# A two-layer transformer block on eight cores: half of one attention's slots copied through DRAM, the convolution moved ahead of the ring, and half of the expert weights loaded later

## The chip, the cores and the metric

The kernel runs on the 8 cores of one Trainium2 chip. Each core computes the output of 256 of the 2 x 1024 rows; four cores share one batch entry, and each of the four repeats the work that needs all 1024 rows. Nothing is exchanged between cores. The time is that of the slowest core, in device microseconds, and a run is summed up by the median of several executions. PE is TensorE, DVE VectorE, ACT ScalarE, POOL GpSimd, SP SyncE, which issues all the DMAs.

## The reference, cut to what matters

```python
xn = layernorm(x)                                          # x: (2, 1024, 128)
x = x + L0_attn(xn, ...) + L0_ffn(xn, ...)                 # gated causal attention; a gated MLP
xn = layernorm(x)
x = x + L1_attn(xn, ...) + L1_ffn(xn, ...)

# L1_ffn: attention with 16 heads of 8, float32, then 8 experts of which each row takes 2
q, k, v = (split_heads(xn @ W) for W in (Wq, Wk, Wv))
ctx = softmax(q @ k.T / sqrt(8)) @ v
out1 = layernorm(xn + ctx @ Wo + bo) * ln1_g + ln1_b
acc = sum(gate[e] * (gelu(out1 @ We1[e] + be1[e]) @ We2[e] + be2[e]) for e in top2)
# L1_attn: a depthwise convolution over the rows, then attention with 16 heads of 8 in bfloat16
xs = conv(xn); xs = xs + xs @ pe_w.T
q, k, v = heads((xs @ qkv_w.T)).astype(bfloat16)
o = softmax(q @ k.T / sqrt(8)) @ v @ out_w.T
```

## The kernel before

The work is one straight program for each engine, written out by hand, with semaphores between them. Layer 0 takes up to about 140 us. What this document is about comes behind it, in three stretches.

**The end of layer 0 and the split.** The last MLP product of layer 0 (`m2`, block 1, helper `last`, L845) goes to PE as four quarters of 128 rows; VectorE adds each to the residual (`last_rows`, L490) and the layer 1 norm follows. `normed_turned` (L1007) turns the normed rows for TensorE, block 0 ahead of `m2` of block 1. Float32 queries and keys of the expert attention are cut into three bfloat16 parts by `split_rest` (L625 to L627), once for each block of 512 keys and once for the core's 256 queries. `convolve` (L634 to L638, three instructions for each block) makes the convolved rows of L1_attn.

**The slots.** A product of two float32 numbers is six products of their parts, so each head takes 48 rows (6 products x 8) of an operand, and a pair of heads lies in one slot of 128 partitions. `fill_slots` makes them: for `("k", s, u)` three matmuls of 512 columns with a 0/1 matrix (`sel_k`, L1048) copy the keys' parts of block s into the rows of pair u, and ScalarE moves the result from PSUM to `kslot[0]` (L1492); for `("q", 0, g)` six matmuls of 256 columns (`sel_q`, L1056) and two moves (L1498) serve two pairs. The list `SLOTS` has 20 of them, in the order in which PE and ScalarE go through it. Three stand ahead of the ring, `FILLS` puts twelve between the ring's first items and `RING_FILLS` puts the last five behind the first five steps.

**The ring.** Both attentions of layer 1 go through it, in 64 steps of 128 keys for 4 heads: groups 0 to 3 are the expert attention, 4 to 7 L1_attn. For each group the row maxima are found first, ahead of use: PE scores 128 queries against all 1024 keys into two PSUM banks (`peak_scores`, L1125), VectorE reduces them (`find_peak`, L667), and two such pairs of banks are used in turn, so PE may be two ahead of VectorE. When a group's 8 maxima are there, GpSimd cuts them into three parts (`split`, L1674 to L1678), PE turns them (`turn_maxima`, L1132, an item of the same two-deep ring), VectorE copies them (L674) and SP sends them into the query slots (`m_t`, L1773), where they become three more rows of the product. A step then has, on PE, the scores of the next step (`key_scores`, L1147), one or two peaks, and `sums` (L1160), which weighs the values; ScalarE takes the exponentials (L1542). `RING_START` is eight peaks, turn 0 and three more peaks; `RING_STEPS` says which steps have two peaks (`TWO_PEAKS`: 0, 1, 3, 7, 12, ...). `beside` hangs other work on steps: the five fills at steps 0 to 4, then the products of the convolved rows, all through PSUM bank 6: `conv_keys` at 5 and 6 (L1078), `conv_values` at 7 and 8 (L1090), `conv_queries` at 9 (L1100). SP stores their bfloat16 results to DRAM and loads them back by heads into `kslot[1]` and `qslot[1]` (`store_conv`, `load_conv`).

GpSimd sets the value tiles of the second attention to one (`clear_values`, a memset at L1649) behind the first split. SP loads half of the expert weights when layer 0 is done with their place and the other half (whose place the 0/1 matrices and hidden layers take until then) behind the maxima of group 1.

```python
for item in RING_START:                 # VectorE, before
    if item == ("turn", 0):
        convolve(1)
    ring_work(*item)
```

## Time and profile before

| | |
|---|---|
| median of 3 runs | 313.66 us (312.48 to 313.82) |
| the profiled execution's own time | 313.35 us |
| its span on the slowest core | 311.6 us (the cores: 308.9 to 311.6) |
| busy share of the span | PE 92%, DVE 62%, ACT 63%, POOL 18% |
| the chain that ended last, by engine | PE 74%, DVE 11%, ACT 8%, issue 3% |
| DMA | 13.67 MB, mean 44 GB/s |

The span runs from the first to the last instruction of the slowest core; what the execution's time has beyond it is launch and end. The chain is followed backwards from the last instruction: at each step to what released it, or to the instruction before it on its engine. A piece of PE in it means that PE went from one piece of work to the next without a wait, so there its time is the sum of what is given to it.

### The profile page before, as it was taken

The numbers are of one execution on the slowest core, as the hardware profiler recorded it, in microseconds if no ns is written. First come the engines' busy times: TensorE is split into PE (matmuls) and PEld (weight loads), VectorE is DVE, ScalarE is ACT, GpSimd is POOL, SyncE is SP. The second block draws the span as 40 slices with busy tenths as digits, with TensorE's granted clock in tenths as the row PEclk, the third lists the DMA queues.
The fourth block names the chain that finished last, engine by engine and source line by source line (L and its number), as shares of the span: only waits on it lengthen the run. The fifth ranks groups of instructions, "written<-read, shape, count | busy, mean of one in ns | idle before, by whom it ended". The sixth has DMA issues, their size and how long they took to land.

```text
span 311.6 us, 4775 instructions; the slowest of 8 cores (308.9 to 311.6 us)
## 1 busy us (share of the span) xinstructions
PE 287.9 (92%) x1756; PEld 163.4 (52%) x1756; DVE 192.7 (62%) x360; ACT 196.8 (63%) x365; POOL 57.4 (18%) x95
## 2 busy tenths in 40 slices
PE   6999989989999997988797899999999899989993
PEld 2455544555455455857542444533444444449993
DVE  3868993988425110546797776488888994514215
ACT  2479875775635636344574667576768799985452
POOL 0071060030007104210006864101101102000000
PEclk9999999999999999999998999999999999999998
DMA  6984111000002000071000005410100000000000
GB/s 158 322 251 80 61 29 72 0 2 0 0 0 103 0 0 1 2 221 51 0 0 1 3 0 166 150 14 11 23 5 1 2 1 3 0 2 0 3 0 17
DMA packets 11367, 13.67 MB, mean 44 GB/s; under 512 B 5192, under 2 KB 8272, under 8 KB 10960
## 3 DMA queue, kind: packets, MB, share of 16 engines
q1 hardware_dynamic: 11344, 13.37, 15.2%
q8 instruction: 14, 0.23, 0.3%
q14 instruction: 9, 0.07, 0.1%
HBM read 12.86 MB, written 0.46 MB: 43 GB/s over the span
## 4 chain that ended last, share of the span: by engine, by line
PE 74%; DVE 11%; ACT 8%; issue 3%; DMA 1%; POOL 1%; ACTq 0%; DVEq 0%; POOLq 0%
PE ps L836 17%; PE ps L1125 7%; PE ps L1147 6%; DVE neg_m L667 6%; PE ps L1160 6%; ACT qk L1542 5%; PE ps L1224 5%; PE ps L829 5%; PE ps L845 5%; PE ps L1274 4%; PE ps L977 3%; PE ps L955 2%; PE ps L881 2%; PE ps L1048 2%; DMA big<-in_L_attn_x 1%
## 5 line engine op out<-in xcount | busy, mean ns | idle before, releaser
L667 DVE TENSOR_REDUCE neg_m<-ps 128x1 f32<-128x1024 f32 x64 | 76.2, 1222 | 19.1 <-PE ps L1125 18.9
L1542 ACT ACTIVATE qk<-ps 128x512 f32<-128x512 f32 (+1 forms) x128 | 72.5, 600 | 15.5 <-PE ps L1147 15.1
L836 PE MATMUL ps<-we,wf 128*128 128x512 f32 x128 | 57.5, 595 | 1.3 <-ACT we L1334 1.2
L836 PEld LDWEIGHTS ps<-we,wf 128*128 128x128 f32 x128 | 23.4, 190 | 27.3 <-issue 26.3
L1300 ACT ACT_TABLE_LOAD x23 | 29.5, 1283 | 1.1 <-PEq L1862 0.7
L1147 PE MATMUL ps<-qslot,kslot 128*128 128x256 bf16 x128 | 24.4, 274 | 0.8 <-issue 0.8
L1147 PE MATMUL ps<-qk,kslot 128*128 128x256 bf16 x128 | 23.0, 275 | 0.4
L1147 PEld LDWEIGHTS ps<-qslot,kslot 128*128 128x128 bf16 x128 | 10.6, 97 | 19.5 <-ACT qk L1542 7.0
L1125 PE MATMUL ps<-kslot,qslot 128*128 128x512 bf16 x64 | 19.5, 390 | 1.1 <-ACT kslot L1492 0.9
L1160 PE MATMUL ps<-qk,wf 128*32 128x256 f32 x256 | 20.5, 391 | 0.0
L1581 ACT ACTIVATE qk<-ps,cols 128x256 f32<-128x256 f32 x32 | 12.9, 473 | 11.7 <-PE ps L1224 11.7
L1125 PE MATMUL ps<-kslot,qk 128*128 128x512 bf16 x64 | 19.1, 380 | 1.2 <-DVE neg_m L667 1.1
L1674 POOL CAST m_split<-neg_m 128x8 bf16<-128x8 f32 x8 | 1.7, 215 | 88.9 <-DVE neg_m L667 88.9
L829 PE MATMUL ps<-big,wf 128*128 128x512 f32 x32 | 15.3, 604 | 2.3 <-issue 2.0
L1224 PE MATMUL ps<-stage_t,we 128*128 128x256 f32 x64 | 16.4, 389 | 0.0
L581 DVE TENSOR_REDUCE nm<-ps 128x1 f32<-128x128 f32 (+7 forms) x8 | 6.1, 758 | 16.3 <-PE ps L957 16.2
L1492 ACT ACTIVATE kslot<-ps,cst 128x512 bf16<-128x512 f32 x16 | 11.0, 687 | 8.2 <-PE ps L1048 8.0
L792 DVE SCALAR_TENSOR_TENSOR stage<-ps,gates,stage 128x128 f32<-128x128 f32 x14 | 4.3, 346 | 19.0 <-PE ps L1274 19.0
L1274 PEld LDWEIGHTS ps<-we,qk 128*128 128x128 f32 x128 | 15.3, 192 | 0.3
L1274 PE MATMUL ps<-we,qk 128*128 128x128 f32 x128 | 15.4, 275 | 0.0
L1147 PEld LDWEIGHTS ps<-qk,kslot 128*128 128x128 bf16 x128 | 9.7, 98 | 10.5 <-ACT qk L1542 5.1
L1048 PE MATMUL ps<-big,we 128*128 128x512 bf16 x48 | 13.5, 393 | 0.7 <-DVE big L627 0.6
(239 smaller groups left out, 461.7 us busy)
## 6 DMA issues: line engine op xcount, KB each, us to landing
we<-in_L_ffn_We SPq DMA_DIRECT2D x2, 1024.0 KB, 7.4
wf<-in_wf SPq DMA_DIRECT2D x1, 1280.0 KB, 20.2
rot<-in_rot SPq DMA_DIRECT2D x1, 1024.0 KB, 12.0
wf<-in_wf SPq DMA_DIRECT2D x1, 1024.0 KB, 14.2
w<-in_w SPq DMA_DIRECT2D x1, 960.0 KB, 9.5
we<-in_sel_k SPq DMA_DIRECT2D x1, 768.0 KB, 4.9
we<-in_sel_q SPq DMA_DIRECT2D x1, 768.0 KB, 5.8
w<-in_w SPq DMA_DIRECT2D x1, 580.0 KB, 15.3
```

Source lines behind the costliest of these rows:

```text
L667: v.tensor_reduce(neg_m[:, g % 2, at:at + 1], pair, AX.X, ALU.max, negate=True).then_inc(S["ring_free"], 1)
L829: ins = mm(ps[:, b, :], wf[:, WF[w] + fc * P:WF[w] + (fc + 1) * P], xn_t[:, blk(n)], start=True, stop=True)
L836: ins = mm(ps[:, bank, :], wf[:, at:at + P], src[:, blk(fc)], start=fc == 0, stop=fc == FC - 1)
L845: ins = mm(ps[:, other if other and j % 2 else bank, tile(j)], src[:, fc * BLK + j * P:fc * BLK + (j + 1) * P], weights[:, fc * D:(fc + 1) ...
L1048: ins = mm(ps[:, bank, :], sel_k[:, at:at + P], k_parts[:, part, blk(s)], start=part == 0, stop=part == PARTS - 1)
L1125: ins = mm(ps[:, bank + f, :], qslot[a][:, own_slot(h), tile(qt)], kslot[a][:, h // 2, blk(f)], start=True, stop=True)
L1147: ins = mm(ps[:, score_bank(n), pair * OWN:(pair + 1) * OWN], kslot[a][:, h // 2, tile(s)], qslot[a][:, own_slot(h), :], start=True, stop= ...
L1160: ins = mm(ps[VW * i:VW * (i + 1), 7, 0:OWN], va[a][:, s, GH * (g % GROUPS) + i, :], probs_of(a, step, (i % 2) * 2 * OWN + (i // 2) * OWN, ...
L1224: ins = mm(ps[:, 2 * (e % 2) + half, m * OWN:(m + 1) * OWN], we1[:, at:at + P], o1_t, start=True, stop=True)
L1274: ins = mm(ps[:, bank, tile(j)], qk[:, e % 2, fc * OWN + j * P:fc * OWN + (j + 1) * P], we2[:, at:at + D], start=fc == 0, stop=fc == FC - 1)
L1300: nc.scalar.add_instruction(mybir.InstLoadActFuncSet(name=nc.get_next_instruction_name(), act_func_set_id=TABLES[name], ins=[], outs=[]))
L1542: fn(probs_of(a, step, par * 2 * OWN, 2 * OWN), ps[:, score_bank(n), :], ACT.Exp, scale=HEAD_SCALE[a]).then_inc(S["probs_done"], 1)
```

## The change

1. Of the expert attention's slots only the first half (pairs 0 to 3, heads 0 to 7, groups 0 and 1) is still made by matmuls: `SLOTS` has 10 entries, all before the ring's first step. `sel_k` and `sel_q` have half their size.
2. The other half (heads 8 to 15) goes through DRAM: `store_parts` writes the parts of those heads, six times each, 18 DMAs in all, and `load_parts` reads them back with four DMAs into the slots. Peak 16, the first of group 2, waits for `p_loaded`. GpSimd sets that half of `kslot[0]` to ones at the start.
3. `convolve` stands behind the split of its block, ahead of the ring, and the products of the convolved rows stand between the items of `RING_START` (`CONV_AT`), in place of fills. Steps 0 to 9 have nothing beside them any more.
4. The memset of the second attention's values stands ahead of the first split, right behind the second `inverse_root` of the norms.
5. The turning of block 0's normed rows stands in the middle of the last `m2`, ahead of its third quarter.
6. SP's queue has a new order: the 18 stores and 4 loads, the maxima of group 0, the first half of the expert weights, the maxima of group 1, the convolved rows and `load_conv(0)`, the maxima of group 2, `load_conv(1)`, the second half of the expert weights, the maxima of group 3.

```diff
+SLOTS = [("k", 0, 0), ("q", 0, 0), ("k", 1, 0), ("k", 0, 1), ("k", 1, 1),
+         ("q", 0, 1), ("k", 0, 2), ("k", 1, 2), ("k", 0, 3), ("k", 1, 3)]
+SLOTS_OF = [3, 10]
+FILLED = PAIRS // 2
-FILLS = (1, 1, 1, 1, 1, 1, 1, 3, 0, 1, 1, 0)
+FILLS = (1, 1, 0, 1, 0, 1, 1, 2, 0, 0, 0, 0)
+CONV_AT = {2: ("keys", 0), 4: ("keys", 1), 7: ("values", 0), 9: ("values", 1), 10: ("queries", 0)}
...
             split_rest(0, 0, "k_hi_kept", ps[:, 1, :], k_parts, blk(0), "k_parts_kept")
+            convolve(0)
             split_rest(0, 1, "q_hi_kept", ps[:, 0, OWN:2 * OWN], q_parts, slice(0, OWN), "q_parts_kept")
             split_rest(1, 0, "k_hi_kept", ps[:, 1, :], k_parts, blk(1), "k_parts_kept")
-            convolve(0)
+            convolve(1)
...
                 for j in range(BT):
+                    if other and j == 2:
+                        normed_turned(0)
...
-                    else:
+                    elif g < len(SLOTS_OF):
                         pe.wait_ge(S["slots_kept"], SLOTS_OF[g])
+                    else:
+                        pe.wait_ge(p_loaded, 16 * 4)
...
+            g.memset(words(kslot[0][:, FILLED:PAIRS, :]), two_ones).then_inc(S["slots_set"], 1)
...
             inverse_root(0, "l_var", 1, EPS0, "l_rs")
-            def clear_values():
-                pool.wait_ge(S["av_ready"], KT)
-                g.memset(va[1], 1.0).then_inc(S["values_set"], 1)
+            pool.wait_ge(S["av_ready"], KT)
+            g.memset(va[1], 1.0).then_inc(S["values_set"], 1)
...
+            def store_parts(dram, side, parts, ready, n, at):
+                sp.wait_ge(S[ready], n)
+                by_product = dram.rearrange("(h m j) t -> m h j t", h=HEADS // 2, j=HD)
+                for m, pair in enumerate(PRODUCTS):
+                    sp.dma_start(by_product[m][:, :, at], parts[P // 2:P, pair[side], at]).then_inc(p_stored, 16)
+            def load_parts():
+                sp.wait_ge(S["slots_set"], 3)
+                sp.wait_ge(p_stored, 16 * 3 * N_PRODUCTS)
+                by_parity = lambda dram: dram.rearrange("(u p r) t -> p r u t", u=PAIRS - FILLED, p=2)
+                for par in range(2):
+                    rows = slice(64 * par, 64 * par + MROW)
+                    sp.dma_start(kslot[0][rows, FILLED:PAIRS, :], by_parity(kp_dram)[par]).then_inc(p_loaded, 16)
+                    sp.dma_start(qslot[0][rows, par * PAIRS + FILLED:(par + 1) * PAIRS, :], by_parity(qp_dram)[par]
+                                 ).then_inc(p_loaded, 16)
...
-            sp.wait_ge(S["y_ready"], BLOCKS)
-            load_first_layers(half)
-            load_second_layers(0)
...
-                if g == 1:
+                if g == 0:
                     sp.wait_ge(S["slots_kept"], len(SLOTS))
                     load_first_layers(0)
                     load_second_layers(half)
+                elif g == 1:
                     store_conv()
+                    load_conv(0)
                 elif g == 2:
-                    load_conv(0)
                     load_conv(1)
+                    sp.wait_ge(S["y_ready"], BLOCKS)
+                    load_first_layers(half)
+                    load_second_layers(0)
```

Three places of the order. **PE, from the seventh peak of the ring's start to the first key scores.** L1125 are peaks, L1048 and L1056 fills, L1132 the turned maxima, L1147 key scores; of the change L1129 are peaks, L1053 fills, L1092 the convolved values, L1136 the turned maxima, L1102 the convolved queries, L1151 key scores. Before:

```order
L1125 MATMUL ps<-kslot,qslot 128x512 x2
L1048 MATMUL ps<-big,we 128x512 x9
L1132 MATMUL ps<-ident_b,m_split 24x128
L1125 MATMUL ps<-kslot,qslot 128x512 x2
L1048 MATMUL ps<-big,we 128x512 x3
L1125 MATMUL ps<-kslot,qslot 128x512 x2
L1056 MATMUL ps<-big,we 128x256 x6
L1125 MATMUL ps<-kslot,qslot 128x512 x2
L1147 MATMUL ps<-qslot,kslot 128x256 x4
```

With the change:

```order
L1129 MATMUL ps<-kslot,qslot 128x512 x2
L1053 MATMUL ps<-big,we 128x512 x6
L1092 MATMUL ps<-w,big 64x64 x16
L1136 MATMUL ps<-ident_b,m_split 24x128
L1129 MATMUL ps<-kslot,qslot 128x512 x2
L1092 MATMUL ps<-w,big 64x64 x16
L1129 MATMUL ps<-kslot,qslot 128x512 x2
L1102 MATMUL ps<-big,rot 128x256 x4
L1129 MATMUL ps<-kslot,qslot 128x512 x2
L1151 MATMUL ps<-qslot,kslot 128x256 x4
```

Between the turned maxima and the first key scores two fills have gone, and the second half of the values and the queries have come.

**PE, two steps of the ring (steps 1 and 2).** L1160 are the sums of step 0, and in the change L1164. Before:

```order
L1160 MATMUL ps<-qk,wf 32x256 x4
L1048 MATMUL ps<-big,we 128x512 x3
L1147 MATMUL ps<-qslot,kslot 128x256 x2
L1125 MATMUL ps<-kslot,qslot 128x512 x2
L1147 MATMUL ps<-qslot,kslot 128x256 x2
L1125 MATMUL ps<-kslot,qslot 128x512 x2
L1160 MATMUL ps<-qk,wf 32x256 x4
L1048 MATMUL ps<-big,we 128x512 x3
```

With the change:

```order
L1164 MATMUL ps<-qk,wf 32x256 x4
L1151 MATMUL ps<-qslot,kslot 128x256 x2
L1129 MATMUL ps<-kslot,qslot 128x512 x2
L1151 MATMUL ps<-qslot,kslot 128x256 x2
L1129 MATMUL ps<-kslot,qslot 128x512 x2
L1164 MATMUL ps<-qk,wf 32x256 x4
L1151 MATMUL ps<-qslot,kslot 128x256 x2
```

The three matmuls of a fill stood between the sums of a step and the key scores of the next; nothing stands there now, and the same holds for steps 2 to 9.

**SP, behind the loads of the 0/1 matrices.** `m_t` are turned maxima, `We` the expert weights. Before:

```order
L1701 DMA we<-in_sel_k 128x1536
L1701 DMA we<-in_sel_q 128x1536
L1701 DMA we<-in_L_ffn_We 128x4x512
L1701 DMA we<-in_L_ffn_We 128x16x128
L1773 DMA qslot<-m_t 3x4x128 x4
L1701 DMA we<-in_L_ffn_We 128x4x512
L1701 DMA we<-in_L_ffn_We 128x16x128
L1753 DMA kb_dram<-big 128x1024
L1755 DMA qb_dram<-big 128x256
```

With the change:

```order
L1715 DMA we<-in_sel_k 128x768 [waits h1_ready]
L1715 DMA we<-in_sel_q 128x768 [waits h1_ready]
L1783 DMA kp_dram<-big 8x8x512 [waits k_parts_kept]
L1783 DMA kp_dram<-big 8x8x512 x5
L1783 DMA qp_dram<-big 8x8x256 [waits q_parts_kept]
L1783 DMA qp_dram<-big 8x8x256 x5
L1783 DMA kp_dram<-big 8x8x512 [waits k_parts_kept]
L1783 DMA kp_dram<-big 8x8x512 x5
L1792 DMA kslot<-kp_dram 48x4x1024 [waits p_stored,slots_set]
L1793 DMA qslot<-qp_dram 48x4x256
L1792 DMA kslot<-kp_dram 48x4x1024
L1793 DMA qslot<-qp_dram 48x4x256
```

22 DMAs have come ahead of the first turned maxima, two of 1 MB have gone from there; behind these rows the expert weights and the convolved rows follow as item 6 says.

## Rows read from the trace of the kernel before

**Rows 1.** Chain of waits, 155 to 205 us: start us, us, what

```profile
156.36 9.16 DVE neg_m L667 x8
...
166.03 0.73 POOL m_rest L1675
...
167.60 0.20 POOL m_rest L1677
...
168.12 0.23 PE ps L1132
...
175.48 0.57 PE ps L1160 x8
...
178.68 0.75 PE ps L1048 x3
...
185.27 0.43 PE ps L1160 x8
...
185.70 0.76 PE ps L1056 x6
...
187.90 1.06 PE ps L1078 x2
...
193.32 1.08 PE ps L1090 x32
...
198.57 1.93 PE ps L1100 x8
...
201.36 0.57 PE ps L1160 x8
```

**Rows 2.** Chain of waits, 205 to 262 us, three neighbouring steps

```profile
218.71 0.57 PE ps L1160 x8
...
220.25 0.57 PE ps L1160 x8
...
222.23 0.57 PE ps L1160 x8
```

**Rows 3.** Windows of one us: PE, PEld, DVE, ACT, POOL busy, PE clock, DMA share, GB/s

```profile
170.00:171.00 1.00, 1.00 (x5) 0.39 (x4) 0.18 (x2) 0.69 (x1) 1.00 (x1) 0.50 0.03 6
```

**Rows 4.** Timeline, 130 to 160 us: start us, us, engine, line, what [idle before <-releaser]

```profile
139.29 1.12 DVE L394 TENSOR_SCALAR stage<-big,mv,rs 128x128 f32<-128x128 f32 x4 [1.56 <-POOL rs L1612]
...
140.46 0.66 PE L1007 MATMUL ps<-cst,stage 128*128 128x128 f32 x4 [1.41 <-DVE stage L394]
...
150.84 0.43 DVE L625 TENSOR_TENSOR stage<-ps,big 128x256 f32<-128x256 f32 x1 [1.79 <-ACT big L1511]
...
153.76 0.48 DVE L634 TENSOR_SCALAR big<-big,cols 128x512 f32<-128x512 f32 x1
...
155.66 0.59 PE L1125 MATMUL ps<-kslot,qslot 128*128 128x512 bf16 x2 [0.87 <-ACT kslot L1492]
```

**Rows 5.** Timeline, 155 to 180 us, SyncE's issue and one memset of GpSimd

```profile
168.12 3.51 POOL L1649 MEMSET big<- 128x4096 bf16 x1
...
168.62 1.66 SPq L1773 DMA_DIRECT2D qslot<-m_t  x2
```

**Rows 6.** Timeline of SyncE, the store of the convolved queries

```profile
200.94 0.33 SPq L1755 DMA_DIRECT2D qb_dram<-big  x1
```

**Rows 7.** DMA issues, the longer list: what, engine, count, KB each, us to landing

```profile
we<-in_L_ffn_We SPq DMA_DIRECT2D x2, 1024.0 KB, 7.4
...
qb_dram<-big SPq DMA_DIRECT2D x1, 64.0 KB, 1.5
```

**Rows 8.** Timeline, 62 to 68 us: GpSimd and VectorE

```profile
63.96 1.26 POOL L1624 TENSOR_TENSOR big<-big 128x512 f32<-128x512 f32 x1 [19.22 <-DVE big L531]
...
63.98 1.78 DVE L534 TENSOR_TENSOR big<-big 128x512 f32<-128x512 f32 x1
```

**Rows 9.** Timeline, 96.7 to 97.3 us: GpSimd and VectorE

```profile
96.80 0.62 POOL L1636 TENSOR_SCALAR rot<-w,cst 128x128 f32<-128x128 f32 x1
...
96.91 0.60 DVE L394 TENSOR_SCALAR stage<-big,mv,rs 128x128 f32<-128x128 f32 x2 [1.33 <-POOL rs L1612]
```

More of the change, by code:

```diff
@@ L56 @@
 FIRST_SLOTS = 3
-SLOTS = [("k", 0, 0), ("q", 0, 0), ("k", 1, 0), ("k", 0, 1), ("k", 1, 1)]
-for _g in range(1, GROUPS):
-    SLOTS += [("k", s, u) for u in (2 * _g, 2 * _g + 1) for s in range(2)] + [("q", 0, _g)]
-SLOTS_OF = [3, 10, 15, 20]
+SLOTS = [("k", 0, 0), ("q", 0, 0), ("k", 1, 0), ("k", 0, 1), ("k", 1, 1),
+         ("q", 0, 1), ("k", 0, 2), ("k", 1, 2), ("k", 0, 3), ("k", 1, 3)]
+SLOTS_OF = [3, 10]
 FIRST_PAIRS = 5
-RING_FILLS = 5
+FILLED = PAIRS // 2
 AHEAD = 11
-FILLS = (1, 1, 1, 1, 1, 1, 1, 3, 0, 1, 1, 0)
-UNFILLED = len(SLOTS) - RING_FILLS
+FILLS = (1, 1, 0, 1, 0, 1, 1, 2, 0, 0, 0, 0)
+CONV_AT = {2: ("keys", 0), 4: ("keys", 1), 7: ("values", 0), 9: ("values", 1), 10: ("queries", 0)}
 TWO_PEAKS = (0, 1, 3, 7, 12, 17, 22, 27)
@@ L281, in build @@
         x3_own, xb_own, x1_own = (r[10][:, n * OWN:(n + 1) * OWN] for n in range(3))
-        sel_k, sel_q = (a.bitcast(BF16) for a in (hid0[0][:, 0:PARTS * PAIRS * P // 2], hid0[1][:, 0:PARTS * PAIRS * P // 2]))
+        sel_k, sel_q = (a.bitcast(BF16) for a in (hid0[0][:, 0:PARTS * FILLED * P // 2], hid0[1][:, 0:PARTS * FILLED * P // 2]))
         own_wq = sb("own_wq", [P, CHUNKS * P])[:, :]
@@ L768, in _ @@
             for item in RING_START:
-                if item == ("turn", 0):
-                    convolve(1)
                 ring_work(*item)
@@ L1046, in fill_slots @@
                         for part in range(PARTS):
-                            at = (part * PAIRS + u) * P
+                            at = (part * FILLED + u) * P
                             ins = mm(ps[:, bank, :], sel_k[:, at:at + P], k_parts[:, part, blk(s)], start=part == 0,
@@ L1054, in fill_slots @@
                             for part in range(PARTS):
-                                at = (part * PAIRS + 2 * u + m) * P
+                                at = (part * FILLED + 2 * u + m) * P
                                 ins = mm(ps[:, bank, m * OWN:(m + 1) * OWN], sel_q[:, at:at + P], q_parts[:, part, :],
@@ L1058, in fill_slots @@
                     ins.then_inc(S["slots_ready"], 1)
-            for u in [*TAIL[0], *TAIL[1]]:
-                unit(*u)
-            normed_turned(0)
-            for u in TAIL[2]:
-                unit(*u)
+            for units in TAIL:
+                for u in units:
+                    unit(*u)
             keys_values(0)
@@ L1202, in gated_bias @@
                 ins.then_inc(S["bias_psum"], 1)
-            steps = (*((n, lambda n=n: fill_slots(UNFILLED + n, UNFILLED + n + 1)) for n in range(RING_FILLS)),
-                     (5, lambda: conv_keys(0)), (6, lambda: conv_keys(1)), (7, lambda: conv_values(0)),
-                     (8, lambda: conv_values(1)), (9, conv_queries), (36, lambda: gather(0)), (39, lambda: project(0, "o", "wo_ready")),
+            steps = ((36, lambda: gather(0)), (39, lambda: project(0, "o", "wo_ready")),
                      (49, turn_out1), (51, route), (58, turn_gates), (60, gated_bias),
@@ L1239, in _ @@
                 filled += FILLS[i]
+                if i in CONV_AT:
+                    kind, half = CONV_AT[i]
+                    if kind == "keys":
+                        conv_keys(half)
+                    elif kind == "values":
+                        conv_values(half)
+                    else:
+                        conv_queries()
             pe.wait_ge(S["lv_kept"], 2)
-            pe.wait_ge(S["slots_kept"], UNFILLED)
+            pe.wait_ge(S["slots_kept"], len(SLOTS))
             for par in range(2):
@@ L1531, in conv_queries @@
                 fn(q_b, ps[:, 6, 0:OWN], ACT.Copy).then_inc(S["bq_kept"], 1)
+            filled = FIRST_SLOTS
+            for i in range(len(RING_START)):
+                fill_slots(filled, filled + FILLS[i])
+                filled += FILLS[i]
+                if i in CONV_AT:
+                    kind, part = CONV_AT[i]
+                    if kind == "keys":
+                        conv_keys(part)
+                    elif kind == "values":
+                        conv_values(part)
+                    else:
+                        conv_queries()
             def exps(g, s):
@@ L1555, in route_exp @@
                 fn(dst, src, ACT.Exp).then_inc(S["route_exp"], 1)
-            beside = {**{n: lambda n=n: fill_slots(UNFILLED + n, UNFILLED + n + 1) for n in range(RING_FILLS)},
-                      5: lambda: conv_keys(0), 6: lambda: conv_keys(1), 7: lambda: conv_values(0),
-                      8: lambda: conv_values(1), 9: conv_queries,
-                      53: lambda: route_exp(1, tk[:, 2, :], tk[:, 0, :]),
+            beside = {53: lambda: route_exp(1, tk[:, 2, :], tk[:, 0, :]),
                       56: lambda: route_exp(2, tk[:, 10, 0:OT], tk[:, 9, 0:OT])}
@@ L1765, in load_conv @@
                                  ).then_inc(slots_loaded[g], 16)
+            def store_parts(dram, side, parts, ready, n, at):
[12 more added lines that the diff above has]
+                                 ).then_inc(p_loaded, 16)
+            store_parts(kp_dram, 1, k_parts, "k_parts_kept", 1, blk(0))
+            store_parts(qp_dram, 0, q_parts, "q_parts_kept", 1, slice(0, OWN))
+            store_parts(kp_dram, 1, k_parts, "k_parts_kept", 2, blk(1))
+            load_parts()
             for g in range(ALL_G):
@@ L1823, in selections @@
 def selections(side):
-    ones = np.zeros((P, PARTS, PAIRS, P), np.uint16)
+    ones = np.zeros((P, PARTS, FILLED, P), np.uint16)
     for m, parts in enumerate(PRODUCTS):
-        for head in range(HEADS):
+        for head in range(2 * FILLED):
             u, par = divmod(head, 2)
```

14 lines of the change are left out of this document (7 added, 7 removed).

## The prediction

> **What bounds the kernel now.** I read the page's shares first (TensorE 92%), then the chain of waits, because a busy share says nothing about stages, and then the timeline around the places where the chain changes engine. In the stretch that the change touches the chain has two faces. From the first peak to the turned maxima of group 0 it lies on VectorE and GpSimd: eight reduces without a gap, 9.16 us, then the split, then at 168.12 the turn [rows 1]. From the sums of step 0 (175.48) to those of step 10 (201.36) it is TensorE without a wait, 25.88 us, and the fills and convolved products stand in it as pieces of their own [rows 1]. So in these ten steps each matmul that goes is time that goes, as long as no other engine comes up from behind. What a step costs with nothing beside it is seen later: 1.54 us with one peak, 1.98 with two [rows 2].
>
> **The change part by part.** All times are of the profiled execution, 313.35 us (span 311.6). The runs' median is 0.31 above it.
>
> *Ahead of the ring.* Block 0's four transposes now stand inside the last MLP product. TensorE waited 1.41 us for them and needed 0.5 more before the product could start [rows 4]. The wait has a second cause that stays (the last gelu), so the gain lies between 0 and 1.4; I take 0.5, the transposes' own place. Against it, `convolve(0)` now stands before the queries' split. VectorE waited 1.79 us there [rows 4]; the convolution takes three instructions of 512 columns, of which the first took 0.48 [rows 4]; with two more of about 0.75 it is 2.0, so it sticks out by some 0.2 and delays the split by that. `convolve(1)` then takes the place that `convolve(0)` had, ahead of the first reduce, at the same length. First peak at 155.3 instead of 155.66 [rows 4]. The longer memset chain of GpSimd at the start and the smaller loads of the 0/1 matrices have nothing waiting for them; I cost them at nothing.
>
> *First peak to sums of step 0.* VectorE's eight reduces stay the bound: a peak on TensorE is 0.43, a fill 0.75, together about the 1.15 of a reduce. In two of the gaps a convolved-keys product of 1.06 [rows 1] stands in a fill's place, which sticks out by about 0.2 each: 155.3 + 0.7 + 9.16 + 0.35 puts the last reduce's end at 165.5, where it was. Then the split. Before, `convolve(1)` ran beside it, and a step of the split that takes 0.20 alone took 0.73 [rows 1]; the five steps took 2.5. With VectorE idle I take 1.3, five of about 0.25. TensorE has two fills and the first half of the values ahead of the turn and is done at about the same moment, so the turn comes at 167.0, 1.1 earlier. Behind it: three peaks (1.3), the second half of the values (1.08), the queries (1.93 [rows 1]) and two handovers through ScalarE that TensorE has to wait for (an estimate, 0.25 each): key scores at 171.8. Before, this piece ran partly at half clock: TensorE stood still for the 1.9 us before the turn, and the granted clock was 0.50, that is 1.2 GHz, in the stretch behind [rows 3]. With a gap of some tenths I take the full clock. The turned maxima are copied at 167.3; before, SP issued at 168.62 [rows 5] and the bytes moved between 170 and 171 [rows 3], 2.4 us later at most, so they land at 169.7 and are not what is waited for, if SP is free (below). Sums of step 0 at 174.2 instead of 175.48.
>
> *Steps 0 to 4: VectorE.* Four fills of 0.75 go here [rows 1], but these five steps hold eight peaks, and a reduce, 1.15 in the row of eight [rows 1], gets no shorter with other work around it; I take 1.2. Reduce 10 starts at 172.0; the turn of group 1, which the two-deep ring lets through only when reduce 17 is done, comes after eight of them, at 181.6, and the sums of step 4 right behind it, at 181.8 instead of 185.27 [rows 1]. So 3.5 us are won by now; by TensorE alone it would be 4.3.
>
> *Steps 5 to 10: TensorE.* Here the fill of step 4 (0.76), two keys (1.06 each), two values (1.08 each) and the queries (1.93) go [rows 1], 6.97 us. What is left is five steps of 1.54 and one of 1.98 [rows 2], 9.7, and 0.35 while VectorE copies the turned maxima: sums of step 10 at 191.8 instead of 201.36, **9.5 us earlier**. Behind step 10 the order on TensorE, VectorE and ScalarE is the old one, so I let the gain stay to the end.
>
> *DMA and SP.* The 18 stores start when the first keys' parts are there, 150.84 less the 1.79 of idle time [rows 4] and less the half us won, so 148.5, and each costs SP what a store costs it, 0.33 and some hundredths to the next [rows 6]: 6 to 7 us of issue spread over three arrivals, the last six from about 153.6. 64 KB landed in 1.5 us [rows 7]. So the last lands near 158; the four loads, just under 1 MB together, are no more than a load of 1 MB at 7.4 us [rows 7]: there by 167. Peak 16 asks at 178. Group 0's maxima are queued behind them on SP and issue at 167.3. The 2 MB of weights behind those are issued by 171 and land by 181, before group 1's maxima go out at 183; those have half a us to spare before the key scores of step 8. I put 0.4 for that and 0.1 for a memset (first rival). The weights' second half comes behind `load_conv(1)`, near 199; group 3's maxima behind it have five steps, 7.7 us, until they are needed, and the weights are used long behind those. I cost both at nothing.
>
> *Sum:* 9.5 less 0.5 is 9.0. 313.35 - 9.0 = 304.35, and with the median's 0.31 above the profiled run **304.7 us**.
>
> **The rivals.**
>
> *The moved memset holds VectorE up.* The memset of 3.51 us [rows 5] now starts when the block 0 norm's root is written, 139.2, a tenth before VectorE's four rescales (L394) that block 0's turning and the chain wait for. The trace has both answers for two such engines: a VectorE product that started 0.02 us behind a GpSimd product took 1.78 instead of about 0.7, as if it had waited for the other's end [rows 8]; the very same rescales, started 0.11 behind a GpSimd rescale, took 0.30 each [rows 9] against 0.28 here [rows 4]. I take the second, since it is the same instruction, and so 0.1. If the memset wins, the rescales start at its end, 142.7, and are done at 143.8 instead of 140.4; TensorE has two quarters of the product done near 141.7 and waits some 2.2 us before it can turn. That is lost, and 1.5 more if the clock falls as it did behind the 1.9 us gap (some three us at half speed): 306.9 to 308.4, say **307.7**. The Trainium skill ("SBUF — State Buffer", section "Who interferes with whom") states this rival as the rule: VectorE's rescales and copies in a two-port mode and GpSimd share a port pair, the one that issues first keeps it for the whole instruction, and the other fully blocks. By that rule the time would be the rival's; [rows 8] agree with it, [rows 9] don't show it.
>
> *The two-deep ring makes TensorE and VectorE wait for each other.* In steps 0 to 4 I let VectorE run without gaps. If it idles 0.35 at each of eight reduces, because TensorE scores a peak only in its place between key scores and sums, 2.8 us of the 3.5 go: **307.5**. For it: in the steps as they are VectorE often waits for scores. Against it: they come late there because TensorE is behind, which it then isn't.
>
> *SP's queue makes it slower.* All of the ring's first key scores hang on group 0's maxima, and these are now behind 18 stores, a wait for their landing, and four loads. If the queue takes them one at a time, each store costs its landing, 18 x 1.5 us [rows 7] from 148.5 to 175.5, the loads another 6, and the maxima land at 184: 12.2 later than the 171.8 at which I need them, more than the 9.0 won: **316.9**. It turns to a loss when they land behind 180.8. Half of it, stores landing near 169, costs 3 to 4: 308. Against it: a store's issue took SP 0.33 us, not its landing [rows 6].
>
> *The change doesn't do what it says* would be slots through DRAM that come too late for peak 16; that has 11 us to spare and is part of the rival above.
>
> **How the numbers follow.** The forecast has 0.52, the memset 0.24, the ring 0.13, the late maxima without a loss 0.06, the loss 0.05. The forecast's own range is 302.1 (no handovers or allowances, TensorE alone the bound in steps 0 to 4) to 306; with the memset and the ring the range is **302.1 to 308.9**. A measurement of this kernel can tell 0.5%, 1.6 us, from no change. Faster: 0.92; the same 0.03 (part of the late maxima); slower 0.05.
>
> **What would show it.** Right: steps 1 to 10 take 17 to 18 us instead of 25.88; no chain piece of fills or convolved products behind the first key scores; a split of 1.3 us; the clock at 1.00 around the turn; TensorE waits for VectorE in steps 1 to 5. Wrong: rescales of over 0.3 us each near 139; key scores of step 0 that wait for a DMA; a new wait at step 8 or 24 for turned maxima, at step 3 for slots. The prediction fails if the sums of step 10 are less than 7 us earlier, or if the part behind step 10 gets longer.

## The result, and the profile after

The changed kernel took **305.24 us** in the median, the kernel before in the same session 313.03; the ratio is 0.9748, with a 95% interval of 0.9735 to 0.9761. The profiled execution of the change took 305.71 us, with a span of 303.9 on the slowest core (302.2 to 303.9) and a granted clock of 0.995 to 1.000 on all eight. A few executions of some kernels were disturbed; ratios and intervals leave them out, so for the two kernels with many of them I give the ratio in place of the median.

The page of the profile after: the granted clock in 40 slices, in tenths, and the shares of the chain.

```profile
PEclk9999999999999999999999999999999999999998
...
PE 70%; DVE 16%; ACT 9%; issue 3%; DMA 1%; POOL 1%; ACTq 0%; DVEq 0%; POOLq 0%
```

The clock is near full in every slice. TensorE's share of the chain fell from 74% to 70%, VectorE's rose from 11% to 16%. Two places of the chain matter here. The first is where the prediction went wrong: the timeline of GpSimd, VectorE and TensorE at the end of layer 0.

```profile
139.62 3.51 POOL L1664 MEMSET big<- 128x4096 bf16 x1
...
139.78 4.01 DVE L398 TENSOR_SCALAR stage<-big,mv,rs 128x128 f32<-128x128 f32 x4 [1.56 <-POOL rs L1630]
...
140.36 2.02 PE L850 MATMUL ps<-w,qk 128*128 128x128 f32 x16 [0.82 <-ACT qk L1358]
143.84 0.66 PE L1012 MATMUL ps<-cst,stage 128*128 128x128 f32 x4 [1.46 <-DVE stage L398]
```

The rescales that took 1.12 us [rows 4] take 4.01, and they end 0.7 us behind the memset. TensorE has the first half of its product done and stands still for 1.46 us. The second is the ring, in the chain of waits of the changed kernel:

```profile
158.10 5.81 DVE neg_m L672 x5
163.92 3.50 DVE neg_m L672 x3
...
167.48 0.20 POOL m_split L1689
...
168.75 0.04 issue
168.80 0.23 PE ps L1136
...
171.40 1.99 PE ps L1102 x8
173.39 0.45 PE ps L1129 x2
173.86 1.24 DVE neg_m L672
...
176.19 0.57 PE ps L1164 x8
...
181.14 3.50 DVE neg_m L672 x3
...
185.50 0.57 PE ps L1164 x8
...
193.66 0.57 PE ps L1164 x8
```

L672 are the reduces, L1136 the turn, L1102 the convolved queries, L1164 the sums of steps 0, 5 and 10. The eight reduces stay without a gap (9.3 us against 9.16 [rows 1]), the split takes 1.3 us (167.48 to 168.75) instead of 2.5, and from step 0 to step 10 it is 17.47 us, where it was 25.88 [rows 1]. There is no fill and no convolved product behind the key scores, and in steps 3 and 4 it is VectorE that the chain runs through.

Layer 0, which the change hardly touches, ends at slightly different moments in each profiled execution (the first rescale starts at 139.29 before [rows 4], at 139.78 here). So the stages are compared by their distance from that rescale, each a row's start less 139.29, 139.78, or 139.14 in the kernel E1 below, which differs from the change in the memset's place alone:

| us behind the first rescale | before | forecast | change | E1 |
|---|---|---|---|---|
| first peak | 16.4 | 16.0 | 17.7 | 16.0 |
| end of the eighth reduce | 26.2 | 26.2 | 27.6 | 26.0 |
| turn of group 0 | 28.8 | 27.7 | 29.0 | 27.3 |
| sums of step 0 | 36.2 | 34.9 | 36.4 | 34.7 |
| sums of step 4 | 46.0 | 42.5 | 43.9 | 42.2 |
| sums of step 10 | 62.1 | 52.5 | 53.9 | 52.2 |
| end of the span | 172.3 | 163.3 | 164.1 | 162.5 |

The change is 1.6 to 1.7 us behind E1 in every line from the first peak on, and E1 follows the forecast within 0.4 us down to step 10. From there to the end all three kernels need the same: 110.24 us before and in the change, 110.3 in E1.

### The profile page after: what moved, and what is told of

It is laid out like the page before. It is cut to its first block, busy times and chain, and to the rows that moved or that the text cites. A ratio compares the mean times of both kernels' runs of the same rounds, so it can differ in the third digit from the quotient of the medians.

```text
span 303.9 us, 4703 instructions; the slowest of 8 cores (302.2 to 303.9 us)
## 1 busy us (share of the span) xinstructions
PE 279.9 (92%) x1720; PEld 159.4 (52%) x1720; DVE 195.2 (64%) x360; ACT 190.8 (63%) x353; POOL 57.7 (19%) x96
## 4 chain that ended last, share of the span: by engine, by line
PE 70%; DVE 16%; ACT 9%; issue 3%; DMA 1%; POOL 1%; ACTq 0%; DVEq 0%; POOLq 0%
PE ps L839 17%; DVE neg_m L672 8%; PE ps L1129 7%; PE ps L1151 6%; ACT qk L1562 6%; PE ps L1164 6%; PE ps L1226 5%; PE ps L832 5%; PE ps L1284 4%; PE ps L850 4%; PE ps L982 3%; PE ps L960 3%; PE ps L886 2%; DMA big<-in_L_attn_x 1%; DVE stage L398 1%
## 5 line engine op out<-in xcount | busy, mean ns | idle before, releaser
L1562 ACT ACTIVATE qk<-ps 128x512 f32<-128x512 f32 (+1 forms) x128 | 73.5, 600 | 20.3 <-PE ps L1151 19.6
L672 DVE TENSOR_REDUCE neg_m<-ps 128x1 f32<-128x1024 f32 x64 | 76.0, 1221 | 11.0 <-PE ps L1129 10.6
L839 PEld LDWEIGHTS ps<-we,wf 128*128 128x128 f32 x128 | 23.4, 190 | 27.3 <-issue 26.3
L1151 PE MATMUL ps<-qslot,kslot 128*128 128x256 bf16 x128 | 24.4, 275 | 0.0
L1151 PE MATMUL ps<-qk,kslot 128*128 128x256 bf16 x128 | 23.0, 275 | 0.4
L1129 PE MATMUL ps<-kslot,qslot 128*128 128x512 bf16 x64 | 19.1, 380 | 1.6 <-ACT kslot L1502 0.9
L1151 PEld LDWEIGHTS ps<-qslot,kslot 128*128 128x128 bf16 x128 | 10.1, 97 | 20.0 <-ACT qk L1562 9.9
L1164 PE MATMUL ps<-qk,wf 128*32 128x256 f32 x256 | 20.5, 391 | 0.0
L1129 PE MATMUL ps<-kslot,qk 128*128 128x512 bf16 x64 | 19.1, 380 | 1.2 <-DVE neg_m L672 1.1
L1226 PE MATMUL ps<-stage_t,we 128*128 128x256 f32 x64 | 16.4, 389 | 0.0
L1151 PEld LDWEIGHTS ps<-qk,kslot 128*128 128x128 bf16 x128 | 9.7, 98 | 10.5 <-ACT qk L1562 5.1
L1226 PEld LDWEIGHTS ps<-stage_t,we 128*128 128x128 f32 x64 | 11.2, 190 | 2.0 <-issue 0.4
L398 DVE TENSOR_SCALAR stage<-big,mv,rs 128x128 f32<-128x128 f32 x22 | 9.1, 616 | 4.5 <-POOL rs L1630 4.4
```

The lines of the kernel that those rows point to most:

```text
L672: v.tensor_reduce(neg_m[:, g % 2, at:at + 1], pair, AX.X, ALU.max, negate=True).then_inc(S["ring_free"], 1)
L839: ins = mm(ps[:, bank, :], wf[:, at:at + P], src[:, blk(fc)], start=fc == 0, stop=fc == FC - 1)
L1129: ins = mm(ps[:, bank + f, :], qslot[a][:, own_slot(h), tile(qt)], kslot[a][:, h // 2, blk(f)], start=True, stop=True)
L1151: ins = mm(ps[:, score_bank(n), pair * OWN:(pair + 1) * OWN], kslot[a][:, h // 2, tile(s)], qslot[a][:, own_slot(h), :], start=True, stop= ...
L1164: ins = mm(ps[VW * i:VW * (i + 1), 7, 0:OWN], va[a][:, s, GH * (g % GROUPS) + i, :], probs_of(a, step, (i % 2) * 2 * OWN + (i // 2) * OWN, ...
L1226: ins = mm(ps[:, 2 * (e % 2) + half, m * OWN:(m + 1) * OWN], we1[:, at:at + P], o1_t, start=True, stop=True)
```

## The experiments

My theory after the result: the forecast's steps hold, but for the memset, which keeps VectorE's rescales waiting until it ends. Beside it stood the question how much of the gain is the fills that went, how much the convolution's move, and whether the granted clock has a part in it.

**E1: the memset behind the first reduce.**

```diff
             pool.wait_ge(S["av_ready"], KT)
+            pool.wait_ge(S["ring_free"], 1)
             g.memset(va[1], 1.0).then_inc(S["values_set"], 1)
```

> The changed kernel with GpSimd's 3.51 us memset started behind the first reduce (about 159) instead of at 139.6. Theory (the memset kept VectorE out for its whole length, and reduces don't mind it, as in the kernel before, where a reduce beside the memset took 1.22): the four rescales near 139.8 take about 1.1 us together instead of 4.01; the transposes inside m2 wait for nothing, the last row add stands at about 144.7 instead of 146.3 and the first peak at about 155.8 instead of 157.5; reduces 1.16 to 1.2 each as they are. Time 303.6, 1.6 below the changed kernel's 305.2. Rival A (the rescales were late for another reason): rescales still about 4, 305.2. Rival B (the memset holds the reduces too): the eight reduces take 12 to 13 us instead of 9.3, 307 to 308.

Measured: 303.74 us (0.9695, 0.9678 to 0.9711), 1.50 below the change. Timeline of E1, VectorE and GpSimd:

```profile
139.14 1.11 DVE L398 TENSOR_SCALAR stage<-big,mv,rs 128x128 f32<-128x128 f32 x4 [1.56 <-POOL rs L1630]
...
155.78 9.31 DVE L672 TENSOR_REDUCE neg_m<-ps 128x1 f32<-128x1024 f32 x8 [0.48 <-PE ps L1129]
...
157.12 3.51 POOL L1665 MEMSET big<- 128x4096 bf16 x1 [18.09 <-DVE neg_m L672]
```

The rescales are back at 1.11 us, and the reduces take 9.31 with the memset beside them, as long as the change's 5.81 and 3.50 without it. The theory holds, both rivals fall.

**E2 and E3: the transposes of block 0 back ahead of the last product**, once with the memset where the change has it (E2), once with E1's (E3).

```diff
 def last(bank, src, weights, ready, other=None):
-    if other and j == 2:
-        normed_turned(0)
...
-for units in TAIL:
-    for u in units:
-        unit(*u)
+for u in [*TAIL[0], *TAIL[1]]:
+    unit(*u)
+normed_turned(0)
+for u in TAIL[2]:
+    unit(*u)
```

> The changed kernel with the four transposes of block 0 back ahead of the last m2; the memset stays at 139.6. Theory (the rescales end at 143.8, and the transposes' place inside m2 hid half of that): TensorE now stands still until 143.8 and has the whole product of 3.6 us behind it, so the last row add moves from 146.3 to about 148.1: 307.0; if the clock falls after the gap of over 3 us as it did at the turn in the profile of before, up to 308.5. Rival (the place of the transposes is worth what the prediction gave it, 0.5): 305.7.

> Both edits of the two runs before: memset behind the first reduce, transposes ahead of the last m2. Theory: rescales of 1.1 us in sum, TensorE waits about 1.4 us for them as in [rows 4], last row add at about 145.2, 0.5 behind the run with the memset moved alone: 304.1. So the place of the transposes would be worth 0.5 without the memset and 1.8 with it. Rival (the two edits are independent): the same difference in both pairs.

Measured: E2 309.78 us, E3 304.43. Without the memset in the way the transposes' place is worth 304.43 - 303.74 = 0.69, near the prediction's 0.5; with it 309.78 - 305.24 = 4.54, two and a half times what I expected from the wait alone (307.0), and E2 is 1.3 above even the 308.5 that I gave for a fallen clock. The rival of independent edits falls. E2's timeline of TensorE and its windows (PE, PEld, DVE, ACT, POOL busy, clock, DMA share, GB/s):

```profile
143.14 1.12 PE L1010 MATMUL ps<-cst,stage 128*128 128x128 f32 x4 [4.30 <-DVE stage L398]
```

```profile
142.00:143.00 1.00, 0.00 (x0) 0.00 (x0) 1.00 (x4) 0.00 (x0) 0.44 (x1) 0.60 0.00 0
143.00:144.00 1.00, 0.86 (x4) 0.86 (x5) 0.09 (x1) 0.00 (x0) 0.00 (x0) 0.50 0.00 0
...
148.00:149.00 1.00, 1.00 (x7) 1.00 (x7) 0.48 (x2) 0.00 (x0) 0.00 (x0) 0.50 0.00 0
149.00:150.00 1.00, 1.00 (x10) 1.00 (x10) 0.62 (x3) 0.00 (x0) 0.00 (x0) 0.98 0.00 0
```

TensorE stood still for 4.30 us and then worked at a granted clock of 0.50, that is 1.2 GHz, for some six us; the four transposes took 1.12 instead of 0.66. In the change the first half of the product lies in that hole, the standstill is 1.46 us, and the clock stays at 1.00. So the part of the change that I valued at half a us is what kept the memset's price at 1.5 and not above 5 (309.78 - 304.43 = 5.35).

**E4 and E11: the memset in pieces, and shorter.** In its place, E4 cuts it into eight pieces of 512 columns, E11 writes the same bytes as 2048 words.

```diff
-            g.memset(va[1], 1.0).then_inc(S["values_set"], 1)
+            for n in range(KT):
+                ins = g.memset(va[1][:, n:n + 1], 1.0)
+            ins.then_inc(S["values_set"], 1)
```

```diff
-            g.memset(va[1], 1.0).then_inc(S["values_set"], 1)
+            g.memset(va[1].rearrange("p k h w -> p (k h w)").bitcast(F32), two_ones).then_inc(S["values_set"], 1)
```

> The changed kernel with the one memset of 4096 columns cut into eight of 512 columns, in the same place and order. Whole-instruction theory: the first rescale gets in at the end of a piece (0.44 us each), and the four rescales stand between pieces: the four end at about 141.5 to 142.7 instead of 143.8, and the time is 304 to 305. Rival A (GpSimd keeps VectorE out as long as it has work): four rescales take about 4 us as they are, 305.2. Rival B (once let in, VectorE keeps GpSimd out): the rescales take about 1.5, 303.7, and the pieces have a gap between them.

> The changed kernel with the memset in its place, of the same bytes but written as 2048 32-bit words instead of 4096 16-bit values; another memset of 2048 words took 1.80 us in the profile of the change, half of 3.51. Theory (the rescales wait for the memset's end, whatever its length): the first rescale ends about 1.8 instead of 3.44 us behind its start, the four take about 2.3 instead of 4.01 and are done before TensorE has its first half of the product, so the transposes hardly wait: 303.7 to 304.0. Rival A (the rescales pay for the memset's bytes, not its length): four rescales of about 4, 305.2. Rival B (a short memset does not hold them): 1.1 to 1.2, 303.7; so only the length of the rescales tells this from the theory.

Measured: E4 305.54 us, E11 303.59. GpSimd and VectorE in E4:

```profile
139.09 3.78 POOL L1665 MEMSET big<- 128x512 bf16 x8
...
139.24 4.28 DVE L398 TENSOR_SCALAR stage<-big,mv,rs 128x128 f32<-128x128 f32 x4 [1.56 <-POOL rs L1630]
```

and in E11:

```profile
139.18 1.80 POOL L1664 MEMSET big<- 128x2048 f32 x1
...
139.33 2.30 DVE L398 TENSOR_SCALAR stage<-big,mv,rs 128x128 f32<-128x128 f32 x4 [1.55 <-POOL rs L1630]
```

In both the four rescales end 0.65 us behind the last memset's end (143.52 and 142.87; 141.63 and 140.98). Half the length is half the wait, and eight pieces without a gap hold VectorE as long as one, so cutting it up doesn't help (my expectation for E4 missed, its rival A was right). At 1.80 us the wait is hidden under the first half of TensorE's product.

**E8: the memset behind the rescales**, beside the last row adds (`pool.wait_ge(S["l_n"], 1)` ahead of it).

> The changed kernel with the memset started behind block 0's rescales (about 140.9) instead of ahead of them, so that it lies beside VectorE's last row adds, their statistics and the norm of block 1. Theory (it keeps VectorE out of SBUF whatever VectorE does there): the row adds or their statistics stand still until about 144.4, but the last row add is asked for only at 144.7, so most of it is made up: last row add about 0 to 0.7 us late, 303.7 to 304.5. Rival (it holds back only the rescales' form of instruction): row adds of 0.29 and statistics of 0.29 as without it, 303.7.

Measured: 303.71 us, as E1. Timeline of E8:

```profile
140.76 3.51 POOL L1665 MEMSET big<- 128x4096 bf16 x1 [1.34 <-DVE stage L398]
...
141.29 0.29 DVE L494 TENSOR_TENSOR big<-big,ps 128x128 f32<-128x128 f32 x1 [0.64 <-PE ps L850]
141.61 0.29 DVE L496 BATCH_NORM_STATS2 st<-big 128x6 f32<-128x128 f32 x1
```

The add of a product from PSUM and the statistics take 0.29 each in the middle of the memset. The time, where theory and rival meet at 303.7, can't tell the two apart; these rows can, and the rival was right: the memset doesn't keep out all that VectorE does, and of the forms seen here it held the rescales alone.

**E7 and E12: the convolved products back in the ring**, beside steps 5 to 9; E12 adds matmuls with an unused result (`idle`) where TensorE then stands still.

```diff
-CONV_AT = {2: ("keys", 0), 4: ("keys", 1), 7: ("values", 0), 9: ("values", 1), 10: ("queries", 0)}
+CONV_AT = {}
...
-            steps = ((36,
+            steps = ((5, lambda: conv_keys(0)), (6, lambda: conv_keys(1)), (7, lambda: conv_values(0)),
+                     (8, lambda: conv_values(1)), (9, conv_queries), (36,
```

```diff
                 ring_work(*item)
                 fill_slots(filled, filled + FILLS[i])
                 filled += FILLS[i]
+                idle({7: 6, 9: 4, 10: 4}.get(i, 0))
```

> The changed kernel with the convolved products back beside steps 5 to 9 of the ring; the slots stay as in the change. Theory (in steps 5 to 9 a product costs its whole length, in the ring's start half of them are hidden beside VectorE's reduces): steps 5 to 9 take back 2 x 1.06, 2 x 1.08 and 1.93 us, 6.2 in sum; between the turn and the sums of step 0 the second half of the values, the queries and their handover go, of which VectorE's three reduces leave about 2.0: 305.2 + 4.2 = 309.4. So of the 9.3 us that the change is worth without the memset's cost, 4.2 would be the convolution's move and about 5 the fills that go. Rival A (the move only shifts work from one place of TensorE's chain to another): 305.2 to 306. Rival B (all of it is hidden in the ring's start): 311.4.

> The run with the convolved products back in the ring (about 313), with matmuls of 128x512 whose result is used by nothing where TensorE stood still: six ahead of the turn (1.3 of the 1.7 us), four behind peak 8 and four behind peak 9. Theory (the clock of 0.50 from 170 to 176 us followed TensorE's standing still at the turn; the move of the convolved products filled that hole): the granted clock stays 1.00, the key scores, peaks and sums of step 0 take 2.0 us and not 3.6, the sums of step 0 come 1.3 to 1.8 us earlier, 311.4 or less. Rival (the clock falls for another reason, or the landing of the turned maxima binds anyway): clock 0.50 or sums of step 0 no earlier than 0.3: 313.

Measured: E7 0.9985 of before (0.9970 to 1.0001), that is 312.6 us, nothing left of the gain; E12 310.85. Windows of E7 and of E12 (as above):

```profile
170.00:172.00 2.00, 1.03 (x2) 0.13 (x2) 2.00 (x3) 0.00 (x0) 1.82 (x3) 0.52 0.36 45
172.00:174.00 2.00, 1.58 (x6) 0.87 (x7) 0.80 (x1) 0.96 (x2) 1.82 (x3) 0.50 0.55 53
```

```profile
170.00:172.00 2.00, 1.47 (x9) 0.71 (x8) 1.93 (x2) 0.22 (x1) 1.82 (x3) 1.00 0.29 89
```

Timeline of TensorE in E7, the turn and the first key scores:

```profile
168.42 0.23 PE L1136 MATMUL ps<-ident_b,m_split 128*24 128x128 bf16 x1 [1.70 <-POOL m_split L1695]
...
172.42 1.01 PE L1151 MATMUL ps<-qslot,kslot 128*128 128x256 bf16 x4 [0.88 <-DMA qslot<-m_t]
```

In E7 TensorE has nothing to do while VectorE and GpSimd finish the maxima, it stands still for 1.70 us before the turn (and twice for 0.9 us behind it), and from 170 to 176 us its clock is at 0.50. The sums of step 0 come 36.4 us behind the first rescale (175.99 less 139.57), no earlier than in the change (36.4), though 3.1 us of products (1.10 and 1.99 in the chain) are gone from that stretch. With the holes filled the clock stays at 1.00 and they come at 34.7 (173.31 less 138.63). The landing of the turned maxima, part of E12's rival, does bind as well: the first key scores wait for it in E7 (0.88 us) and in E12 (0.53), and start 32.8 (172.42 less 139.57) and 32.7 us (171.36 less 138.63) behind the first rescale, where in the change they start at 33.9 (173.66 less 139.78). So an emptier stretch brings the key scores 1.1 us forward and no more, and the clock's 1.7 us lie between them and the sums. Steps 5 to 10 then pay for the products, as the chain of E7 shows with the sums of steps 0, 5 and 10:

```profile
175.99 1.01 PE ps L1164 x8
...
185.75 0.57 PE ps L1164 x8
...
199.78 0.57 PE ps L1164 x8
```

Between the last two lie 14.03 us, against 8.16 in the change: 5.9 us for 6.2 of products. I had expected 309.4, since I let the start of the ring win 2.0 of that back; the clock took 1.7 of it. The profiled execution is E7's fastest (312.13, 6.4 above the change's 305.71), and its rows show 0.4 of them in steps 0 to 5, 5.9 in steps 5 to 10 and 0.3 behind; where E7's other executions lose up to 1.5 more is not shown. E12 shows one thing more, in its chain of waits:

```profile
203.65 1.76 DMA qslot<-m_t
...
216.84 4.04 DMA qslot<-m_t
```

Convolved rows that are ready later are stored and loaded later, SP's queue moves with them, and the maxima of groups 2 and 3 (the latter behind the 2 MB of weights) come too late for the key scores. These wait for them 2.6 us in sum, and this core loses 2.75 us from step 10 to step 23 against the change (25.15 and 22.40), so E12's time is not the price of the products alone.

**E10: the length of five fills put back** behind steps 0 to 4, three matmuls of 128x512 each.

```diff
                     sums(g, s)
+                    if t < 5:
+                        if t == 0:
+                            pe.wait_ge(S["bq_kept"], 1)
+                        idle(3)
```

> The changed kernel with three matmuls of 128x512 put back behind each of the steps 0 to 4, the length of the fills that went from there; their result is used by nothing. Theory (TensorE had some slack in steps 0 to 4, because VectorE's reduces bind there: the sums of step 4 came 7.5 us behind those of step 0 and not the 6.6 or so that TensorE alone needs): four fills of 0.75 ahead of the sums of step 4 cost 3.0 less 0.7 of slack, the fifth costs 0.75: 305.2 + 3.0 = 308.2. Rival A (VectorE hides all but the last): 306. Rival B (all five in full): 309.0.

Measured: 307.87 us, 2.63 above the change, for 5 x 0.75 = 3.75 us of matmuls. So some 1.1 us of them found room beside VectorE, which is the bound in these steps when the fills are gone; the theory (3.0) holds better than full price or none.

**E5 and E9: the queries behind the last peak, the turn one item later**, both on E1.

```diff
-CONV_AT = {2: ("keys", 0), 4: ("keys", 1), 7: ("values", 0), 9: ("values", 1), 10: ("queries", 0)}
+CONV_AT = {2: ("keys", 0), 4: ("keys", 1), 7: ("values", 0), 9: ("values", 1), 11: ("queries", 0)}
```

E9 has besides:

```diff
-    start.insert(2 * GH, ("turn", 0))
+    start.insert(2 * GH + 1, ("turn", 0))
```

> The run with the memset behind the first reduce (303.74) with one more edit: the convolved queries' product of 1.99 us stands behind the last peak of the ring's start (peak 10) and no longer ahead of it. Theory (between the turn and the sums of step 0 the chain is VectorE's third reduce, which is late because its peak stands behind the queries; steps 0 to 4 then follow VectorE): peak 10 is scored 2 us earlier, its reduce ends about 1.2 earlier, TensorE's queries lie beside it, the sums of step 0 come 1.0 earlier (33.7 instead of 34.7 us behind the first rescale) and all behind it too: 302.7. Rival A (TensorE's own work or the landing of the turned maxima binds there): 303.7, and key scores wait for a DMA. Rival B (VectorE's lead is lost again in steps 0 to 4): sums of step 0 earlier, sums of step 5 not: 303.7.

> The run before with the queries last, and the turn of group 0's maxima one item later in the ring, behind peak 8. Theory (VectorE stands still for 2.1 us during the split and the turn, and is the bound from then to step 4): peak 8 is reduced beside the split, the three reduces end 0.5 us earlier, the copy of the turned maxima about 0.8 later, which they can bear: 302.2, about 0.5 below the run with the queries last alone. Rival (the turned maxima land later than the key scores ask, about 171): the sums of step 0 no earlier or up to 0.8 later, 302.7 to 303.5.

Measured: E5 **302.91 us** (0.9660, 0.9643 to 0.9677), E9 302.75 (0.9658, 0.9639 to 0.9677). E5 is 0.83 below E1: its sums of step 0 come 33.8 us behind the first rescale (173.35 less 139.55) instead of 34.7. E9 can't be told from E5, so the half us that I expected of it did not come: its sums of step 0 stand at 33.7 (172.83 less 139.12). In E5's chain the stretch behind the turn is already TensorE's alone, so an earlier reduce, which is what E9 adds, finds nobody waiting:

```profile
166.91 0.23 PE ps L1136
167.14 0.54 PE ps L1129 x2
167.67 1.08 PE ps L1092 x32
168.75 0.16 issue
168.91 0.81 PE ps L1129 x3
169.72 1.78 PE ps L1102 x8
171.51 0.44 PE ps L1151 x4
171.94 0.86 PE ps L1129 x4
172.81 0.55 PE ps L1151 x4
173.35 0.57 PE ps L1164 x8
```

The late landing that I had as the rival did not show either: in E9 the first key scores start at 170.88, 0.13 us behind the queries. E5 and E9 are faster than both the kernel before and the change.

**E6: the second half of the weights early**, where the kernel before issued it: `sp.wait_ge(S["y_ready"], BLOCKS)`, `load_first_layers(half)` and `load_second_layers(0)` stand ahead of the stores.

> The changed kernel with the second half of the expert weights (2 MB) issued where the kernel before issued it, behind the last rows of layer 0's MLP and ahead of the 18 stores, instead of in the ring. Theory (nothing waits for them, before or after; the stores at 150 are far behind their 7 us): 305.2, within 0.3. Rival A (the loads hold the stores or the four loads up, these land later than group 0's maxima can bear): key scores of step 0 later by over 0.5 us, 306 or more. Rival B (the place in the ring costs something, because group 3's maxima stand behind the weights): 304.5 or less, with the sums of step 24 earlier.

Measured: 0.9732 of before (0.9706 to 0.9758, from two executions of 304.98 and 305.30 us) against 0.9748 for the change: no difference. The theory holds; in the change it is the order of SP's queue that carries no cost, as its maxima land in time.

## Why the prediction was right, and where it was wrong

The predicted 304.7 us was 0.5 below the measured 305.24, and most of its steps hold. One failed, 1.4 us too low, and what was too high (the allowance of 0.4 for late maxima, and some 0.3 by step 10) makes up for about half of that, so that the time came out so near is in part luck.

- **The failed step** is "I take the second, since it is the same instruction, and so 0.1" for the memset. The first rival's mechanism happened: it cost 1.50 us (305.24 against 303.74), not 0.1. The prediction's own sign for it, rescales of over 0.3 us each near 139, is there: the four took 4.01. I chose between two pairs of instructions by the VectorE side of the pair, and took the one whose rescales were the same [rows 9]; what differs is GpSimd's side, a memset, which neither group shows. The rule that the prediction cited from the Trainium skill, "SBUF — State Buffer", section "Who interferes with whom", gave the right answer here.
- The rival's own price, 307.7, was too high in both its parts. It let TensorE wait 2.2 us and the clock fall; the wait was 1.46, and the clock stayed at 1.00. The rescales ended 0.66 us behind the memset, not 1.1, and the half product 2.6 us behind the first rescale (142.38 less 139.78), not 2.4. E2, without the half product in that hole, shows a fallen clock, behind a wait of 4.30 us.
- **Ahead of the ring**: -0.35 predicted for the first peak; E1 shows -0.4 (16.0 against 16.4). With the transposes ahead of the product (E3) it stands at 16.6, so their place gives 0.6, and the convolution takes the 0.2 that was forecast.
- **First peak to step 0**: reduces without a gap, the split in 1.3 us, the clock at 1.00 around the turn; the sums of step 0 1.3 earlier predicted, 1.5 in E1. The clock is a large part of why: E7 gets nothing out of an emptier stretch, E12, with the clock kept up, 1.7 us.
- **Steps 0 to 4, VectorE**: 7.6 us predicted (174.2 to 181.8), 7.5 in the change, and E10 shows the slack on TensorE that goes with it. The rival of the two-deep ring, with VectorE idle at each reduce, did not happen; VectorE in the changed kernel:

```profile
177.55 7.07 DVE L672 TENSOR_REDUCE neg_m<-ps 128x1 f32<-128x1024 f32 x6 [0.20 <-PE ps L1129]
```

- **Steps 5 to 10, TensorE**: 10.0 predicted (181.8 to 191.8), 9.9 in the change (43.9 to 53.9 in the table).
- **DMA and SP**: a store took SP 0.64 us (3.87 for six), twice the 0.33 I had from [rows 6], and the four loads were issued by 165.7, where I had them landed by 167. It cost nothing, as no matmul waits for them; and of the allowance of 0.4 for group 1's maxima nothing is seen, as no matmul of the ring waits for turned maxima in the change (two weight loads do, 0.4 us each, with the matmuls ahead of them still running). SP in the changed kernel:

```profile
150.66 3.87 SPq L1783 DMA_DIRECT2D kp_dram<-big  x6
...
165.27 0.44 SPq L1793 DMA_DIRECT2D qslot<-qp_dram  x1
169.30 1.63 SPq L1805 DMA_DIRECT2D qslot<-m_t  x2
170.97 1.69 SPq L1715 DMA_DIRECT2D we<-in_L_ffn_We  x2
```

So with the memset out of the way the forecast was too high by about one us (303.74 against 304.7), with it too low by half a us. Two of the prediction's figures don't come out of what it names: the three terms given for the 302.1 come to 1.8 us (0.5 of handovers, 0.5 of allowances, 0.8 in steps 0 to 4), which is 302.9, and between the key scores at 171.8 and the sums of step 0 at 174.2 it has 2.4 us without a term (2.5 in E1, 171.34 to 173.87).

What each part gives when it alone is undone, from the runs: the convolution's move 7.4 us (E7 against the change, 312.6 to 305.2), the fills that left steps 0 to 4 2.6 (E10), the transposes' place 4.5 (E2), or 0.7 with the memset out of the way (E3 against E1), the memset's place a loss of 1.5 (E1). Even with the 0.7 they come to 9.2 and not to the 7.8 measured: undoing one part brings losses of its own, in E2 and E7 the fallen clock, and E7's time scattered more (312.1 to 313.6) than the others'. The slots' way through DRAM without the convolution's move is E7 itself; the move with all slots still made by matmuls was not tried.

## What to carry to other kernels

A piece of work that moves to an idle engine must be looked up for what it holds on a neighbour, by both instructions of the pair: here a memset was free beside reduces and adds from PSUM, and dear beside rescales from SBUF to SBUF that a chain waits for. Work put where the busiest engine stands still can be gained twice, once where it no longer stands (5.9 us) and once by the clock that doesn't fall (1.7). And the bad answer of two is to be priced with the other parts of the same change in place: one of them cut the memset's price from 5.35 us to 1.50.

## What the runs showed of the hardware that was not expected

The same four rescales took 1.11 us with nothing on GpSimd (E1) and 4.01 when a memset of 3.51 had started 0.16 us ahead of them. Four others, earlier in the changed kernel, had GpSimd products beside them that had started 0.11 ahead; GpSimd's and VectorE's timeline there:

```profile
97.28 3.06 POOL L1654 TENSOR_SCALAR rot<-w,cst 128x128 f32<-128x128 f32 x4
...
97.39 1.19 DVE L398 TENSOR_SCALAR stage<-big,mv,rs 128x128 f32<-128x128 f32 x4 [1.32 <-POOL rs L1630]
```

These are not held, as in [rows 9]. So it is not only who starts first; GpSimd's instruction seems to decide too. That is read from two places, as no run puts a product in the memset's place. The Trainium skill ("SBUF — State Buffer", section "Who interferes with whom") says that whoever issues first keeps the shared ports for its whole instruction. The memset's rows agree; the rows of the products differ, as GpSimd was first there too and VectorE went on, and the measurement stands. The Trainium skill says there too that on this chip a reduce never contends, and that an instruction with one input from SBUF outside the two-port modes doesn't; the reduces' 9.31 us (E1) and the adds' 0.29 (E8) agree.

- Eight memsets without a gap held VectorE for their whole 3.78 us; it did not get in between them (E4).
- A memset of the same bytes took 1.80 us as 32-bit words and 3.51 as 16-bit values (E11).
- The granted clock fell to 0.50 behind standstills of TensorE of 4.30 us (E2) and 1.70 us (E7, with two of 0.9 soon behind it), and stayed at 1.00 behind one of 1.46 (the change).
